# Attention head by head: maxima, exponentials and turns signalled per head, with the router and the late sequences in a new order

## Chip, cores and metric

One Trainium2 chip, one of its cores. The metric is device time in microseconds of one execution of the program. TensorE multiplies (PE in the profile, PEld are its weight loads), VectorE is DVE, ScalarE is ACT, GpSimd is POOL, SyncE is SP.

## The reference

Two layers over x of 8 sequences x 256 tokens x 256 features.

```python
x = x + L0_attn(layernorm(x)) * silu(L0_ffn(layernorm(x)))    # linear attention of 32 heads, int8 feed-forward
xn = layernorm(x)
# layer 1, attention: 16 heads of 16, causal, per sequence
scores = where(causal, (xn @ Wq.T + bq) @ (xn @ Wk.T + bk).T / 4, -inf)      # per head
s = softmax(scores) @ (xn @ Wv.T + bv) @ Wo.T + bo
# layer 1, experts: 8 experts, the two best for each token, and one shared expert
score = sigmoid(xn @ gate_w.T); sel = top_k(score + expert_bias, 2)
g = sum over sel of expert(xn * score) + shared(xn)           # expert: silu(a @ w1.T) * (a @ w3.T) @ w2.T
x = x + s * silu(g)
```

The change lies in layer 1 alone, except for one small buffer.

## The kernel before

The program is three blocks of hand-written instruction streams, one stream for each engine, that meet at semaphores: `normalise`, `linear_attention` (layer 0, until about 692 us) and `layer_one`. All that follows is in `layer_one`.

A sequence is a *batch* b of 8 (`BATCHES`). Its 16 heads are worked in pairs, so a batch has eight *steps* m of one pair each (`TWOS = 8`), and the pairs of the whole program are numbered g = 8 b + m. One pair passes through this loop:

- TensorE, `scores(g)` (L2259, L2263): eight matmuls and two with the causal mask write the scores of both heads into one of two double banks of PSUM, one bank for each head, 384 columns of 512.
- VectorE, `maxima(g)` (L1726, L1727): one reduce over both heads' 256 columns of the second half of the tokens, one over both heads' 128 columns of the first; then `max_done` is raised once.
- ScalarE, `exps(g)` (L2068, L2070): waits for `max_done`, does two exponentials for each head (256 and 128 columns, with row sums), raises `exp_done` once, behind the fourth.
- TensorE, `turns(g)` (L2272): waits for `exp_done`, transposes six blocks of 128x128 into the turn banks, three for each head.
- VectorE, `copy_turns(g)` (L1734): copies both turn banks to SBUF; `turns(g+1)` waits for it.
- TensorE, `product` (L2291), every second step: probabilities times values for two pairs.

In batch 0 `scores(g+1)` stands ahead of `turns(g)` and waits for the exponentials of g (`early`); from batch 1 on `scores(g+2)` stands behind `turns(g)` (`ahead`). Each engine takes its stream in order, so a wait holds all that is behind it.

Around the loop stands the rest. For each batch: `project_qk` of the next batch in two halves at the steps that `later(b)` names, with `queries` on VectorE (L1714) and `keys` on ScalarE (L2040) one step later; `turn_sums` (L2385), `scale_heads` (L1747), `project_out` (L2395) and `finish` (L1755) of the batch before in steps 1 to 3; `invert_sums` (L1742) in steps 4 and 7, which GpSimd's `spread_sums` (L1564) spreads. Bank 0 is shared by `project_qk`, `turn_sums`, `project_out` and the router's `count`.

The router works on VectorE in batch 1, one or two functions behind the maxima of a step: `router_choices` (step 0), `router_best` and half of `router_places` (1), the other half and `router_pairs` (2, with the cast L1818), `router_tiles` (3), `router_rows` (4, from L1852), `router_owners` (5, from L1868). Between pairs and tiles TensorE does `count` (L2304, L2307). Each link raises `route`.

In batches 2 and 3 ScalarE scales token rows for the experts (`scale_rows`, L2086), and GpSimd sends them to memory with indirect DMAs (`send_rows`, L1575), 32 of them. Then come the experts (about 838 to 908 us), 28 units that fill TensorE. They stand between batches 3 and 4 (`CUT = 4`, `AT = 32`).

In batches 4 to 7 the *late sequences* close each batch q of the output: GpSimd fetches its parts with four indirect DMAs (`fetch_parts`, L1584) and adds pairs (`pair_parts`, L1591); VectorE adds the shared part (`sum_parts`, L1887) in step g = `SUMMED[q]`; ScalarE does a tanh (`gate`, L2119) in the same step; VectorE multiplies (`gate`, L1892, and `multiply`, L1898) in the step behind; GpSimd adds x (`add`, L1596) and SyncE stores. `fetch_parts(q)` waits until `gate(q-2)` has freed its buffer.

## Time and profile before

| what | us |
|---|---|
| median of three runs | 1028.65 |
| lowest and highest | 1028.42, 1035.88 |
| the profiled execution | 1032.82 |
| its span, first to last instruction | 1031.1 |
| mean granted TensorE clock in it | 0.985 |

The profile is of one execution; its span is what the rows below are cut from, and the 1.7 us between it and the execution's time lie around it. A granted clock of 1.0 is 2.4 GHz, 0.5 is 1.2 GHz.

### The profile page before, as it was taken

What the parts mean: (1) busy time and instruction counts of PE and PEld (TensorE: products, weight loads), DVE (VectorE), ACT (ScalarE), POOL (GpSimd) and SP (SyncE); (2) the same over time, 40 slices, a digit from 0 to 9 for tenths busy, and PEclk for the clock granted to TensorE, in tenths of its full rate; (3) what the DMA queues carried; (4) which work ended last, traced back from release to release, by engine and by line L of the source; (5) the groups of instructions that cost most, each with busy time, mean ns of one, the idle gap of its engine ahead of it and who ended that gap; (6) DMA issues with size and microseconds to landing.
All of it is one profiled execution on the core that took longest, in us unless ns stands there. A gap on an engine that the chain in (4) does not pass through costs nothing. (4 is left out here: it accounts for less than half of the span.)

```text
span 1031.1 us, 22916 instructions
## 1 busy us (share of the span) xinstructions
PE 976.0 (95%) x7996; PEld 818.7 (79%) x7996; DVE 685.8 (67%) x1606; ACT 564.0 (55%) x1328; POOL 401.5 (39%) x407
## 2 busy tenths in 40 slices
PE   4999999999999999999999999997979989999887
PEld 3888888888888888888888888876757679976664
DVE  6866655665665666656665666789587746668776
ACT  7545545544544554544554555447657846665543
POOL 6425223423432432423422333575435630036651
PEclk9999999999999999999999999999889999999889
DMA  6500100100100100010010000001101235532220
GB/s 214 218 1 1 53 1 1 52 0 0 51 0 0 50 0 0 0 51 0 0 51 0 0 1 2 1 26 58 63 16 47 78 111 181 181 124 83 82 83 21
DMA packets 29036, 49.05 MB, mean 48 GB/s; under 512 B 3293, under 2 KB 23773, under 8 KB 28893
## 3 DMA queue, kind: packets, MB, share of 16 engines
q1 hardware_dynamic: 25899, 39.81, 11.5%
q0 software_dynamic: 3072, 8.39, 2.6%
q8 instruction: 39, 0.64, 0.3%
q14 instruction: 26, 0.21, 0.1%
HBM read 34.43 MB, written 18.87 MB: 52 GB/s over the span
## 5 line engine op out<-in xcount | busy, mean ns | idle before, releaser
L494 POOL TENSOR_TENSOR gated_lo<-gated,gated_hi 128x512 fp32r<-128x512 f32 x63 | 81.7, 1297 | 344.9 <-ACT gated_hi L629 344.9
L725 DVE SCALAR_TENSOR_TENSOR gated<-th,two 128x512 f32<-128x512 f32 x64 | 44.0, 688 | 121.1 <-ACT sq L634 116.8
L742 DVE TENSOR_TENSOR acc<-bank,acc 128x512 f32<-128x512 f32 x128 | 88.1, 689 | 44.4 <-PE bank L1103 42.6
L951 PE MATMUL bank<-xn_hi,w_hi 128*128 128x512 f32 x254 | 107.4, 423 | 0.9 <-ACT q L584 0.9
L705 DVE TENSOR_TENSOR aw<-two,decay 128x256 f32<-128x256 f32 x256 | 106.5, 416 | 1.0 <-PE two L1023 1.0
L951 PE MATMUL bank<-xn_lo,w_hi 128*128 128x512 f32 x254 | 100.6, 396 | 0.0
L951 PE MATMUL bank<-xn_hi,w_lo 128*128 128x512 f32 x254 | 100.4, 395 | 0.0
L1042 PE MATMUL two<-aw,v 128*64 128x256 f32 (+1 forms) x1024 | 97.3, 332 | 0.0
L712 DVE TENSOR_TENSOR q_lo<-q,q_hi 128x512 fp32r<-128x512 f32 x64 | 51.0, 797 | 67.5 <-ACT q_hi L588 67.5
L1042 PEld LDWEIGHTS two<-aw,v 128*64 128x64 f32 x1024 | 63.4, 136 | 27.2 <-DVE aw L706 0.2
L2068 ACT ACTIVATE prob<-two,nmax 128x256 f32<-128x256 f32 x128 | 60.9, 475 | 43.7 <-DVE nmax L1727 43.5
L502 POOL TENSOR_TENSOR ssq<-ssq,sq 128x512 f32<-128x512 f32 x64 | 83.6, 1307 | 0.0
L1734 DVE COPY probT<-two 128x768 f32<-128x768 f32 x64 | 60.9, 951 | 33.0 <-PE two L2272 32.6
L584 ACT ACTIVATE q<-bank 128x512 f32<-128x512 f32 x64 | 38.4, 600 | 71.0 <-PE bank L951 68.5
L1023 PE MATMUL two<-q_hi,k_hi 64*128 64x256 f32 (+1 forms) x512 | 74.7, 288 | 0.0
L1103 PE MATMUL bank<-wo_hi,gated_hi 128*128 128x256 f32 x256 | 73.1, 285 | 1.1 <-DVE gated_lo L732 0.9
L2272 PE MATMUL two<-ident,prob 128*128 128x128 f32 x384 | 57.8, 290 | 16.5 <-ACT prob L2070 15.2
L1103 PE MATMUL bank<-wo_lo,gated_hi 128*128 128x256 f32 x256 | 72.4, 283 | 0.0
L1103 PE MATMUL bank<-wo_hi,gated_lo 128*128 128x256 f32 x256 | 72.1, 282 | 0.0
L706 DVE TENSOR_TENSOR aw<-two,decay 128x128 f32<-128x128 f32 x256 | 72.0, 281 | 0.0
L1023 PE MATMUL two<-q_lo,k_hi 64*128 64x256 f32 (+1 forms) x512 | 71.6, 275 | 0.0
L1023 PE MATMUL two<-q_hi,k_lo 64*128 64x256 f32 (+1 forms) x512 | 71.3, 274 | 0.0
(288 smaller groups left out, 2885.0 us busy)
## 6 DMA issues: line engine op xcount, KB each, us to landing
w_stage<-in_w SPq DMA_DIRECT2D x16, 640.5 KB, 4.9
parts<-xs SPq DMA_DIRECT2D x28, 256.0 KB, 2.2
wqkv<-rows SPq DMA_DIRECT2D x20, 256.0 KB, 2.9
raw<-in_w SPq DMA_DIRECT2D x4, 768.0 KB, 4.7
x<-in_x SPq DMA_DIRECT2D x4, 512.0 KB, 6.0
yg<-parts SPq DMA_DIRECT2D x8, 256.0 KB, 2.8
out<-xo SPq DMA_DIRECT2D x7, 256.0 KB, 2.2
wqkv<-in_wqkv SPq DMA_DIRECT2D x1, 776.0 KB, 9.4
```

The costliest lines, as they stand in the source:

```text
L494: pool.tensor_tensor(gated_lo[:, s % 2, :], gated[:], gated_hi[:, s % 2, :].bitcast(F32), ALU.subtract).then_inc(gated_split, 1)
L502: pool.tensor_tensor(ssq[:, g * GROUP:(g + 1) * GROUP], ssq[:, g * GROUP:(g + 1) * GROUP], sq[:], ALU.add).then_inc(ssq_added, 1)
L705: dve.tensor_tensor(aw[:, j, 0:2 * P], bank[SCORE[j]][:, 0:2 * P], decay[:, head, :], ALU.mult)
L706: dve.tensor_tensor(aw[:, j, 2 * P:3 * P], bank[SCORE[j]][:, 2 * P:3 * P], decay[:, head, 0:P], ALU.mult).then_inc(decayed, 1)
L742: dve.tensor_tensor(part, out[:], part, ALU.add).then_inc(acc_done, 1)
L951: last = pe.matmul(out, a[:, i, c, cols], b[:, c, toks], start=(c == 0 and a is w_hi and b is xn_hi), stop=(c == CH - 1 and a is w_lo))
L1023: part = pe.matmul(bank[SCORE[2 * b + h]][:, o:o + n], a[rows(h), keys:keys + P], m[rows(h), queries], start=(a is k_hi and m is q_hi), st ...
L1042: last = pe.matmul(out, v[:, s // 2 % 2, 2 * b + tile, s % 2, r], cols, start=(tile == 0), stop=(tile == 1))
L1103: last = pe.matmul(out[:, m * HID:(m + 1) * HID], a[:, s % 2, toks], b[i][:], start=(a is gated_hi and b is wo_hi), stop=(a is gated_lo))
L1734: dve.tensor_copy(probT[:, r:r + 2, :], turn_banks()[:, :, 0:3 * P]).then_inc(turn_copied, 1)
L2068: act.activation(prob[:, r, 0:2 * P], s[:, i, 0:2 * P], ACT.Exp, bias=nmax[:, n, 1:2], accum_out=sums[:, 1, h:h + 1])
L2272: last = pe.transpose(bank[6 + i][:, to * P:(to + 1) * P], prob[:, 2 * (g % 2) + i, block * P:(block + 1) * P], ident[:])
```

## The change

`max_done` and `exp_done` are raised once for each head; VectorE does two reduces for each head in place of two for a pair; ScalarE waits for each head's maxima, and `turns` waits for each head's exponentials ahead of its three transposes. All waits that count these semaphores count twice as far. VectorE does the first maxima ahead of the first copy of values.

The router's functions move: places in steps 2 and 3, pairs in step 4, tiles in 6, rows in 7, owners in step 0 of batch 2; the count from step 3 to 5; the projections of batch 2's queries and keys from steps 4 and 6 to 3 and 7, with the wait for the router's tiles on the second instead of the first. `scale_rows` goes by `sent_in`, which spreads 32 rows over the steps 17 to 31. The late sums come in other steps (`SUMMED`), ScalarE's tanh one step behind the sum and VectorE's gate two. GpSimd's sequence of fetches, pairs, adds and spreads is new. A buffer `apart` of 352 bytes in each partition is placed ahead of all later ones and not used.

```diff
--- before.py
+++ after.py
@@ -99,6 +99,9 @@
         row_i = ksb("row_i", [P, 2], I32)
         par = ksb("par", [P, 2], F32)
         bqm = ksb("bqm", [P, 2, CH], F32)
+
+
+        ksb("apart", [P, 88], F32)
         wqkv_in = keep.enter_context(nc.semaphore("wqkv_in"))
         cleared = keep.enter_context(nc.semaphore("cleared"))
         rows_d = nc.dram_tensor("rows", (ROUTED * P, HID), F32, kind="Internal").ap()
@@ -1179,7 +1182,7 @@
 
 
 FIRST = 4
-SUMMED = [AT + after for after in (4, 8, 11, 15, 18, 22, 27, 30)]
+SUMMED = [AT + after for after in (4, 7, 10, 13, 16, 21, 26, 29)]
 
 
 def ahead(g):
@@ -1200,7 +1203,12 @@
 
 def later(b):
 
-    return (6, 7) if b == 0 else (4, 6) if b == 1 else (3, 5)
+    return (6, 7) if b == 0 else (3, 7) if b == 1 else (3, 5)
+
+
+def sent_in(u):
+
+    return 2 * TWOS + 1 + u * (2 * TWOS - 1) // 32
 
 
 def place_of(g):
@@ -1632,35 +1640,35 @@
         fetch_parts(0)
         fetch_parts(1)
         pair_parts(0)
+        pair_parts(1)
         spread_sums(4, 0)
+        fetch_parts(2)
         add(0)
-        fetch_parts(2)
-        pair_parts(1)
         spread_sums(4, 1)
         spread_values(6)
+        pair_parts(2)
+        fetch_parts(3)
         add(1)
-        fetch_parts(3)
-        pair_parts(2)
-        add(2)
-        fetch_parts(4)
         spread_sums(5, 0)
         pair_parts(3)
+        fetch_parts(4)
+        add(2)
         spread_sums(5, 1)
+        pair_parts(4)
+        fetch_parts(5)
+        add(3)
         spread_values(7)
-        add(3)
-        fetch_parts(5)
-        pair_parts(4)
+        fetch_parts(6)
+        pair_parts(5)
         add(4)
-        fetch_parts(6)
         spread_sums(6, 0)
-        pair_parts(5)
+        pair_parts(6)
+        spread_sums(6, 1)
+        fetch_parts(7)
         add(5)
-        fetch_parts(7)
-        spread_sums(6, 1)
-        pair_parts(6)
+        pair_parts(7)
+        spread_sums(7, 0)
         add(6)
-        spread_sums(7, 0)
-        pair_parts(7)
         spread_sums(7, 1)
 
     @block.vector
@@ -1723,9 +1731,10 @@
 
             dve.wait_ge(scored, g + 1)
             s, n = score_banks(g), 2 * g % len(ORDER)
-            dve.tensor_reduce(nmax[:, n:n + 2, 1], s[:, :, 0:2 * P], AX.X, ALU.max, negate=True)
-            dve.tensor_reduce(nmax[:, n:n + 2, 0], s[:, :, 2 * P:3 * P], AX.X, ALU.max, negate=True)\
-                .then_inc(max_done, 1)
+            for i in range(2):
+                dve.tensor_reduce(nmax[:, n + i, 1:2], s[:, i, 0:2 * P], AX.X, ALU.max, negate=True)
+                dve.tensor_reduce(nmax[:, n + i, 0:1], s[:, i, 2 * P:3 * P], AX.X, ALU.max, negate=True)\
+                    .then_inc(max_done, 1)
 
         def copy_turns(g):
 
@@ -1735,7 +1744,7 @@
 
         def invert_sums(b, f):
 
-            dve.wait_ge(exp_done, TWOS * b + TWOS // 2 * (f + 1))
+            dve.wait_ge(exp_done, 2 * TWOS * b + TWOS * (f + 1))
 
             wait(dve, rsum_done, 2 * b - 1 + f)
             heads = slice(f * HH, (f + 1) * HH)
@@ -1943,9 +1952,9 @@
         constants()
         moments(3)
         minus_mean(2)
+        maxima(0)
         values(0)
         layer0_branch(FIRST)
-        maxima(0)
         queries(0, 1)
         minus_mean(3)
         for b in range(BATCHES):
@@ -1988,15 +1997,17 @@
                     router_choices()
                 if b == 1 and m == 1:
                     router_best()
+                if b == 1 and m == 2:
                     router_places(0, TILES // 2)
-                if b == 1 and m == 2:
+                if b == 1 and m == 3:
                     router_places(TILES // 2, TILES)
+                if b == 1 and m == 4:
                     router_pairs()
-                if b == 1 and m == 3:
+                if b == 1 and m == 6:
                     router_tiles()
-                if b == 1 and m == 4:
+                if b == 1 and m == 7:
                     router_rows()
-                if b == 1 and m == 5:
+                if b == 2 and m == 0:
                     router_owners()
                 if m == 4:
                     invert_sums(b, 0)
@@ -2005,7 +2016,7 @@
                 for q in range(BATCHES):
                     if g == SUMMED[q]:
                         sum_parts(q)
-                    if g == SUMMED[q] + 1:
+                    if g == SUMMED[q] + 2:
                         gate(q)
                         if q < BATCHES - 1:
                             multiply(q)
@@ -2054,8 +2065,6 @@
 
         def exps(g):
             b, m = g // TWOS, g % TWOS
-            act.wait_ge(max_done, g + 1)
-
             wait(act, turned, g - 1)
             if g == AT + 1:
                 act.wait_ge(h_turned, PARTS2)
@@ -2065,11 +2074,12 @@
             for i in range(2):
                 n = 2 * m + i
                 h, r = ORDER[n], 2 * (g % 2) + i
+                act.wait_ge(max_done, 2 * g + i + 1)
                 act.activation(prob[:, r, 0:2 * P], s[:, i, 0:2 * P], ACT.Exp, bias=nmax[:, n, 1:2],
                                accum_out=sums[:, 1, h:h + 1])
                 last = act.activation(prob[:, r, 2 * P:3 * P], s[:, i, 2 * P:3 * P], ACT.Exp, bias=nmax[:, n, 0:1],
                                       accum_out=sums[:, 0, h:h + 1])
-            last.then_inc(exp_done, 1)
+                last.then_inc(exp_done, 1)
 
         def copy_heads(b):
             act.wait_ge(pv_done, b + 1)
@@ -2169,11 +2179,11 @@
                     keys(b, 1)
                 if (b, m) in STAGED_AT:
                     high_staged(STAGED_AT.index((b, m)))
-                if 2 <= b < CUT:
-                    for u in range(2):
-                        scale_rows(16 * (b - 2) + 2 * m + u)
+                for u in range(32):
+                    if 2 <= b < CUT and sent_in(u) == g:
+                        scale_rows(u)
                 for q in range(BATCHES):
-                    if g == SUMMED[q]:
+                    if g == SUMMED[q] + 1:
                         gate(q)
         copy_heads(BATCHES - 1)
 
@@ -2210,10 +2220,11 @@
                     pe.wait_ge(lo_done, BATCHES - 2)
                 elif b:
                     pe.wait_ge(s1_done, b - 1)
-                    pe.wait_ge(route, 16)
             else:
                 pe.wait_ge(q_done, 2 * b + 1)
                 pe.wait_ge(k_done, 2 * b + 1)
+                if b == 2:
+                    pe.wait_ge(route, 16)
             toks = slice(b * SEQ, (b + 1) * SEQ)
             for i in range(2):
                 w = slice(i * HID + f * P, i * HID + (f + 1) * P)
@@ -2241,7 +2252,7 @@
             if n % HH == 0:
                 pe.wait_ge(q_done, 2 * b + n // HH + 1)
                 pe.wait_ge(k_done, 2 * b + n // HH + 1)
-            wait(pe, exp_done, scored_before(g))
+            wait(pe, exp_done, 2 * scored_before(g))
             if g == TWOS:
                 for t in range(BT):
                     pe.wait_ge(v_read[t], BATCHES)
@@ -2264,10 +2275,10 @@
             last.then_inc(scored, 1)
 
         def turns(g):
-            pe.wait_ge(exp_done, g + 1)
             wait(pe, turn_copied, g)
 
             for i in range(2):
+                pe.wait_ge(exp_done, 2 * g + i + 1)
                 for to, block in ((0, 2), (1, 0), (2, 1)):
                     last = pe.transpose(bank[6 + i][:, to * P:(to + 1) * P],
                                         prob[:, 2 * (g % 2) + i, block * P:(block + 1) * P], ident[:])
@@ -2299,6 +2310,8 @@
 
             pe.wait_ge(route, 9)
             pe.wait_ge(s1_done, 1)
+            pe.wait_ge(q_done, 5)
+            pe.wait_ge(k_done, 5)
             pe.wait_ge(tabled, 3)
             pe.wait_ge(consts, 7)
             pe.matmul(bank[0][:, 0:TE + EXPERTS], before[:], chosen[:].rearrange("p t e -> p (t e)"), start=True, stop=False)
@@ -2462,7 +2475,7 @@
                         turn_sums(b - 1)
                     if m == 2:
                         project_out(b - 1)
-                if b == 1 and m == 3:
+                if b == 1 and m == 5:
                     count()
                 if b + 1 < BATCHES:
                     if m == later(b)[0]:
```

VectorE in batch 1, steps 2 and 3, before (MAX_INDEX are places, L1818 to L1825 pairs, L1755 is finish):

```order
L1811 MAX_INDEX g<-g 128x8 x8
L1734 COPY probT<-two 128x768
L1726 TENSOR_REDUCE nmax<-two 128x2
L1727 TENSOR_REDUCE nmax<-two 128x2
L1811 MAX_INDEX g<-g 128x8 x8
L1818 CAST topf<-g 128x32
L1822 TENSOR_TENSOR g<-numberf,topf 128x128 x2
L1825 TENSOR_TENSOR chosen<-g 128x128
L1734 COPY probT<-two 128x768
L1755 TENSOR_TENSOR acc<-bank,bo 128x512
```

The same engine after the change, from the places of step 3 to the end of step 4:

```order
L1820 MAX_INDEX g<-g 128x8 x8
L1743 COPY probT<-two 128x768
L1722 TENSOR_SCALAR qm<-bank,par,bqm 128x256 x2
L1735 TENSOR_REDUCE nmax<-two 128x1
L1736 TENSOR_REDUCE nmax<-two 128x1
L1735 TENSOR_REDUCE nmax<-two 128x1
L1736 TENSOR_REDUCE nmax<-two 128x1
L1827 CAST topf<-g 128x32
L1831 TENSOR_TENSOR g<-numberf,topf 128x128 x2
L1834 TENSOR_TENSOR chosen<-g 128x128
L1751 RECIPROCAL rinv<-sums 128x2x8
```

The pairs went from behind the places of step 2 to behind the maxima of step 4, `finish` is no longer behind them, and a pair of heads has four reduces of one column each.

TensorE ahead of the count, before (batch 1, step 3: a turns, the scores of step 5, the count):

```order
L2272 MATMUL two<-ident,prob 128x128 [waits turn_copied,exp_done]
L2272 MATMUL two<-ident,prob 128x128 x5
L2259 MATMUL two<-kT,qm 128x256 [waits exp_done]
L2259 MATMUL two<-kT,qm 128x256
L2259 MATMUL two<-kT,qm 128x128 x2
L2263 MATMUL two<-causal,identb 128x256 x2
L2304 MATMUL bank<-chosen,before 128x136 [waits tabled,consts1,s1_done,route]
```

And after the change (step 5):

```order
L2283 MATMUL two<-ident,prob 128x128 [waits exp_done,turn_copied]
L2283 MATMUL two<-ident,prob 128x128 x2
L2283 MATMUL two<-ident,prob 128x128 [waits exp_done]
L2283 MATMUL two<-ident,prob 128x128 x2
L2270 MATMUL two<-kT,qm 128x256 [waits exp_done]
L2270 MATMUL two<-kT,qm 128x256
L2270 MATMUL two<-kT,qm 128x128 x2
L2274 MATMUL two<-causal,identb 128x256 x2
L2317 MATMUL bank<-chosen,before 128x136 [waits k1_done,tabled,q1_done,consts1,s1_done,route]
```

The turns has a second wait in its middle, and the count, two steps later, waits for the queries and keys that now use the bank ahead of it.

GpSimd in the late sequences, before, from the second and third fetch on (L1584 fetch, L1591 pair, L1564 spread_sums, L1596 add, L1550 spread_values):

```order
L1584 DMA yg<-parts,at_i 128x256 x8
L1591 TENSOR_TENSOR yg<-yg 128x512
L1564 TENSOR_TENSOR rsum<-rinv,one 128x128 x2
L1596 TENSOR_TENSOR xo<-x,gy 128x512
L1584 DMA yg<-parts,at_i 128x256 x4
L1591 TENSOR_TENSOR yg<-yg 128x512
L1564 TENSOR_TENSOR rsum<-rinv,one 128x128 x2
L1550 TENSOR_TENSOR vm<-acc,bv 128x8x16 x4
L1596 TENSOR_TENSOR xo<-x,gy 128x512
```

After the change:

```order
L1592 DMA yg<-parts,at_i 128x256 x8
L1599 TENSOR_TENSOR yg<-yg 128x512 x2
L1572 TENSOR_TENSOR rsum<-rinv,one 128x128 x2
L1592 DMA yg<-parts,at_i 128x256 x4
L1604 TENSOR_TENSOR xo<-x,gy 128x512
L1572 TENSOR_TENSOR rsum<-rinv,one 128x128 x2
L1558 TENSOR_TENSOR vm<-acc,bv 128x8x16 x4
L1599 TENSOR_TENSOR yg<-yg 128x512
L1592 DMA yg<-parts,at_i 128x256 x4
```

The second pair moved ahead of the first spread of sums, and the fetch of batch 2's parts moved ahead of the first add; the next spread of sums stands behind both.

## Rows read from the trace of the kernel before

**Rows 1.** Windows by stage: stretch, its length, busy us (instructions) by engine, PEclk, DMA

```profile
695.00:736.00 41.00, 33.46 (x303) 28.56 (x302) 33.29 (x81) 30.32 (x110) 23.73 (x33) 1.00 0.20 66
736.00:770.00 34.00, 29.09 (x223) 22.15 (x223) 25.65 (x99) 15.81 (x61) 8.05 (x12) 0.80 0.11 36
770.00:832.00 62.00, 55.15 (x528) 41.51 (x527) 44.05 (x80) 48.90 (x178) 40.60 (x53) 1.00 0.18 63
908.00:1031.00 123.00, 106.52 (x919) 77.22 (x917) 91.64 (x156) 65.89 (x280) 61.19 (x71) 0.93 0.25 78
744.00:760.00 16.00, 11.64 (x107) 8.13 (x105) 15.18 (x69) 7.82 (x30) 5.42 (x7) 1.00 0.06 17
```

**Rows 2.** Windows of the four stretches at a low granted clock (same columns)

```profile
736.20:743.30 7.10, 7.03 (x35) 5.95 (x36) 3.16 (x6) 2.31 (x11) 0.39 (x2) 0.53 0.29 108
760.20:767.10 6.90, 6.82 (x53) 4.86 (x54) 5.27 (x18) 4.24 (x14) 0.00 (x0) 0.52 0.03 10
968.30:979.30 11.00, 10.94 (x57) 7.85 (x58) 6.49 (x10) 5.27 (x24) 7.10 (x7) 0.53 0.30 95
995.80:1003.20 7.40, 6.64 (x40) 4.43 (x42) 3.73 (x8) 3.79 (x18) 4.59 (x5) 0.54 0.37 111
```

**Rows 3.** Page, costliest groups: busy, mean ns of one, idle before, releaser

```profile
L2068 ACT ACTIVATE prob<-two,nmax 128x256 f32<-128x256 f32 x128 | 60.9, 475 | 43.7 <-DVE nmax L1727 43.5
...
L1734 DVE COPY probT<-two 128x768 f32<-128x768 f32 x64 | 60.9, 951 | 33.0 <-PE two L2272 32.6
...
L2272 PE MATMUL two<-ident,prob 128*128 128x128 f32 x384 | 57.8, 290 | 16.5 <-ACT prob L2070 15.2
```

**Rows 4.** One line's instructions, L2272 on TensorE from 908 us: releaser, us, times

```profile
  ACT prob L2070: 10.9, 10
```

**Rows 5.** Waits, 700 us to the end: waiter, releaser, us, times, longest

```profile
ACT thy L2119 <- DVE yg L1887: 16.4, 7, 4.8
...
PE two L2259 <- ACT prob L2070: 6.0, 6, 2.2
```

**Rows 6.** Timeline: one pair's maxima and the weight loads of a turns

```profile
801.02 0.68 DVE L1726 TENSOR_REDUCE nmax<-two 128x2 f32<-128x512 f32 x1
801.10 0.64 PEld L2272 LDWEIGHTS two<-ident,prob 128*128 128x128 f32 x6 [0.20 <-issue]
...
801.62 0.42 DVE L1727 TENSOR_REDUCE nmax<-two 128x2 f32<-128x256 f32 x1
```

**Rows 7.** Timeline: the transposes of the sums of batch 4

```profile
941.23 0.47 PEld L2385 LDWEIGHTS bank<-ident,rsum 128*128 128x128 f32 x4
```

**Rows 8.** Timeline around the count of batch 1

```profile
754.10 3.72 POOL L1522 TENSOR_TENSOR w_lo<-raw,w_hi 128x512 fp32r<-128x512 f32 x3 [5.70 <-ACT w_hi L2022]
...
756.73 1.13 DVE L1818 CAST topf<-g 128x32 f32<-128x32 uint32 x1
...
760.28 0.22 PE L2304 MATMUL bank<-chosen,before 128*128 128x136 bf16 x1 [3.45 <-issue]
```

**Rows 9.** Timeline of VectorE: the router's late pieces

```profile
765.84 0.48 DVE L1852 TENSOR_TENSOR g<-g 128x128 f32<-128x128 f32 x2
...
767.80 0.25 DVE L1742 RECIPROCAL rinv<-sums 128x16 f32<-128x16 f32 x1
...
771.79 1.12 DVE L1868 TENSOR_TENSOR g<-numberf,end 128x320 f32<-128x320 f32 x1
...
773.95 0.95 DVE L1734 COPY probT<-two 128x768 f32<-128x768 f32 x1
```

**Rows 10.** One line's instructions: L1575 on GpSimd and L742 on VectorE, ns min/median/max

```profile
L1575 POOL DMA_INDIRECT rows<-xs,at_i x32: 954/960/1249, 782.6 to 832.9; - x32
...
L742 DVE TENSOR_TENSOR acc<-bank,acc x128: 677/692/692, 52.9 to 691.0; 128x512 f32<-128x512 f32 x128
```

**Rows 11.** Timeline: a tanh of the late batches and the turns behind it

```profile
966.07 0.63 ACT L2119 ACTIVATE thy<-yg 128x512 f32<-128x512 f32 x1 [2.28 <-DVE yg L1887]
...
968.36 1.29 PE L2272 MATMUL two<-ident,prob 128*128 128x128 f32 x6 [1.69 <-ACT prob L2070]
```

## The prediction

> **What bounds the kernel now.** I read the page's costliest groups first, then the windows by stage, the list of waits, and the timeline where the windows show something odd. Layer 0 ends near 692 us and the diff leaves its order alone, so all that can move lies behind. There the windows show what TensorE leaves unfilled: 7.5 of 41 us in batch 0, 4.9 of 34 in batch 1, 6.9 of 62 in batches 2 and 3, 16.5 of 123 in batches 4 to 7 [rows 1]. VectorE is next, with 33.3, 25.7, 44.1 and 91.6 us. The reader is to see two more things. From 744 to 760 us, in batch 1, VectorE is busy for 15.2 of 16 us and TensorE for 11.6: VectorE bounds that piece. And four stretches ran at a granted clock of 0.52 to 0.54, nearly wholly at 1.2 of 2.4 GHz [rows 2]. Where TensorE bounds, a stretch D at the lower level holds work that the higher one does in D/2.
>
> The costliest groups name the loop of a pair of heads [rows 3]: ScalarE waited 43.5 us for the maxima, TensorE 15.2 us for exponentials in front of the turns, VectorE 32.6 us for the turns. Of the 15.2, 10.9 lie in batches 4 to 7 [rows 4]. The scores waited another 6.0 us, and ScalarE's tanh 16.4 us for the sums that it reads [rows 5].
>
> **Per head instead of per pair.** In one pair the two reduces start 0.60 us apart and the second lasts 0.42 [rows 6], so the first exponential may start after 1.02 us. By heads it may start after a reduce of 256 columns, 0.42 us as here, less an overlap of 0.08, and one of 128. 256 columns more cost 0.68 - 0.42 = 0.26 us, so 128 fewer make it 0.29. That is 0.63 us: exponentials start 0.4 us earlier where ScalarE waited for maxima. In the turns three of six transposes now run while the second head is still in ScalarE; the six loads take 0.64 us [rows 6], so 0.3 us goes from each wait for an exponential. Together 0.7 us per pair that waits. The matmuls of the turns waited 10 times in batches 4 to 7 [rows 4], about 15 times in all, so 10 us would be the most, and waits shorter than 0.7 give less.
>
> The price is four reduces instead of two: 2 x (0.33 + 0.21) = 1.08 from start to start against 0.60 + 0.34 = 0.94 us, so 0.14 us on VectorE, 64 times, 9 us. It is covered where VectorE waits for the turns, and on the path in batches 0 and 1. Each turns has a wait more on TensorE. The four transposes of the sums carry waits too and began without idle time [rows 7]; the turns show 0.20 us of "issue" [rows 6]. So between 0 and 64 x 0.2 = 13 us; I take 0, as half of the six now hides behind ScalarE where TensorE waits.
>
> By place. Batch 0: the scores' 6.0 us of waits [rows 5] give 0.4 x 5, the reduces take 0.14 x 8. Moving the first maxima ahead of the copy of the values gains nothing, because ScalarE's router exponentials stand in front of exps(0) and need that copy. Gain 1 us, between -1 and 2.5. Batches 2 and 3: of 15.2 - 10.9 = 4.3 us of waits I take half, 2 us, between 0 and 4.3; VectorE idles there 18 of 62 us [rows 1] and hides its part. Batches 4 to 7 come below.
>
> **The router.** Before, places and pairs were crowded into steps 1 and 2, and TensorE's count in step 3 stood for 3.45 us [rows 8]: it waits for the pairs and for finish(0), which VectorE reaches behind both. After it TensorE worked from 760.2 to 767.1 at 0.52 [rows 2]. Now one piece stands in each of steps 1, 2, 3, 4, 6 and 7, and the count in step 5. I walked both queues with the durations of the rows: finish(0) ends near 757.4, and project_qk(2,0), which needs it too, waits some 0.8 us instead of the count's 3.45, 2.65 us gained. The count finds the pairs done, or nearly: 4 us of TensorE's work lie before it from the copy of step 4 on, 4.7 of VectorE's. If the gap goes, the low clock behind it goes: 6.9 / 2 = 3.4 us. The pairs also become cheaper. Their cast of 128x32 took 1.13 us, and it ended as GpSimd's subtracts did, at 754.10 + 3.72 = 757.82, while a reduce over 256 columns takes 0.42 [rows 6, 8]. In step 4 GpSimd stands waiting for the inverse that comes behind the pairs. (The Trainium skill, page "SBUF — State Buffer", section "SBUF: two separate sides", says that VectorE's two-port forms and GpSimd take one port pair for a whole instruction each and the loser blocks: by that rule the cast agrees, and adds and gates of the late batches that now fall together could cost as much each, where I put nothing.)
>
> The other side: the router's rows of step 7 (765.84 to 767.80, 1.96 us), a copy, queries(2,1) with 0.9, maxima with 1.08 and the owners (771.79 to 773.95, 2.16 us) now follow each other on VectorE across the seam of batches 1 and 2 [rows 9]. By my walk the copy of step 1 starts near 778.7 and ends near 779.6, and TensorE, whose next transposes need it, has run dry at 777.1: 2.5 us lost. Sum of the router: 2.65 + 3.4 - 2.5 = 3.5 us; the walk as a whole, which counts VectorE's freed time too, gives 4.4 by step 3 of batch 2. I take 4 us, between 0 (the clock falls in the new gap) and 7.
>
> The sends of rows start one step later in ScalarE's order, yet no later than before if all ahead of them is earlier: 32 of 0.96 us stood between 782.6 and 832.9 [rows 10], so GpSimd has room. The last ones still follow the last exponential, so the tail into the experts moves with the attention. The experts keep their length.
>
> **The late sequences.** The tanh stood directly behind the sum that VectorE does at the end of the same step. At 966.07 it had waited 2.28 us, the exponentials came after it, TensorE stood for 1.69 us [rows 11], and 11 us at 0.53 followed [rows 2]. The stretch from 995.8 has the same pattern. One step later the sum is there: the 16.4 us of ScalarE's waits go. Of TensorE's 10.9 us I take half, less part of VectorE's 32 x 0.14 = 4.5, so 3.5 us; and of the two low stretches (11.0 and 7.4, worth 9.2 us) a little over half, 5 us. Against it: buffers come free a step later, and GpSimd's fetch(2) of four transfers (0.96 us and an issue each [rows 10], some 5 us) now stands ahead of add(0) and spread_sums(4,1). That one ends near 941.4 by my walk; TensorE wanted it at 941.23 [rows 7] and wants it earlier now. 0.5 us lost. Sum 8 us, between 0 and 14.
>
> The 352 bytes of "apart" shift each later buffer. L742 writes to 16 places 128 times and always takes 677 to 692 ns [rows 10], so no row depends on an address and I take 0. The bound is 15 ns on each of VectorE's 1606 instructions, some 2 us on the path either way.
>
> **Sum.** 1 + 2 + 4 + 8 = 15 us off the profiled execution's 1032.8 us: 1017.8. That execution lies 4.2 us above the median of 1028.65; off the median it is 1013.6. Some low stretches may be missing in the median runs, and then less is to be won there: I take 1015.
>
> **Rivals.** (a) The waits change only their name: VectorE, with 9 us more work and the queue at the seam, is what TensorE waits for. For it: 15.2 of 16 us in batch 1, 91.6 of 123 late. Against it: 32.6 us of its own waits for turns. Then only the count's gap and its clock count, less 1: 5 us, 1024. (b) Slower: GpSimd's chain decides. fetch(2) to fetch(5) start a step later; if pair(2) ends after VectorE's step 10 of the second half, the sums wait with the copy of the turns behind them. Four such gaps of 2 us are 8; the two low stretches stay and one more of 11 us comes (5.5); the router gives nothing, since its new gap drops the clock for 7 us, and the heads' gain goes to the reduces: 1028.65 + 13.5 = 1042. Against it: spread_sums and pairs have some 0.6 us to spare in my walk. (The Trainium skill, page "TensorE: Matmul & The Clock Gate", section "HAM oscillation — how this bites in real kernels", says that bursts parted by waits run at half rate again and again; the trace has it both ways: 4.4 us unfilled from 744 to 760 at 1.00, and 1.69 us ahead of a stretch at 0.53.) (c) All does what it says, and each low stretch but the first goes: 2.5 + 4 + 7 + 14 = 27 us, 1001.
>
> **Chances.** Forecast 0.60 (its own range 1008 to 1020), (a) 0.23, (b) 0.07, (c) 0.10. About 1%, 10.3 us, is what a measurement of this kernel tells from no change. Below 1018.4 lie most of the forecast and all of (c), 0.67; (a), and the forecast's upper end are within 1%, 0.27; (b) and its like above, 0.06. The range for eight in ten, 1004 to 1026, leaves out (b) and the better half of (c).
>
> **What would show it.** Right: under 1 us before the count and no low clock behind it; ScalarE's waits for maxima near 25 instead of 43.5 us; the tanh's wait for the sum near 0; fewer than four low stretches; VectorE busy 7 to 9 us longer. Wrong: a wait of turns for VectorE's copy over 3 us in the first steps of batch 2, with the clock falling; sums that wait for GpSimd; "issue" before the fourth transpose; layer 0 ending at another time.

## The result and the profile after

The changed kernel takes 1020.60 us (median of five executions, 1019.97 to 1028.25) against 1031.27 us of five executions of the kernel before (the three of the table above and two more). The ratio is 0.9897, 95% interval 0.9863 to 0.9931: 10.6 us less. Executed again later, it took 1021.62 us against 1032.38, ratio 0.9888 (0.9849 to 0.9927). The forecast was 1015, range 1004 to 1026. In short: about half of the gain is the late sequences' and the unused buffer's, the other half is more time at full clock, of which no single edit is shown to be the source; the signals per head and the router's new order add nothing that could be measured, and the clock moves the time from one execution to the next by more than any part gives.

The profiled execution took 1025.3 us with a span of 1023.6 and a mean granted clock of 0.985, the clock of the profiled execution before, so the two traces can be laid side by side. First busy time and instructions by engine, from the page of the changed kernel:

```profile
span 1023.6 us, 23039 instructions
...
PE 973.3 (95%) x7996; PEld 820.1 (80%) x7996; DVE 695.5 (68%) x1734; ACT 563.7 (55%) x1328; POOL 403.6 (39%) x407
```

VectorE has 128 instructions and 9.7 us more than the 685.8 us of before. Where the 7.5 us between the spans come from is read from the starts of copy_turns(g) on VectorE; I call it copy g. The table has the starts of copy 0 and the time between copies, and in brackets for how many us of it TensorE stood at the lower granted clock. The third row is a second profiled execution of the changed kernel (e9 below):

| kernel (span) | copy 0 | 0 to 7 | 7 to 20 | 20 to 31 | 31 to 32 (experts) | 32 to 63 (late) |
|---|---|---|---|---|---|---|
| before (1031.1) | 702.80 | 36.7 (3.0) | 53.7 (10.7) | 35.3 (0) | 85.9 (0) | 107.3 (17.1) |
| changed (1023.6) | 699.60 | 35.3 (1.3) | 52.6 (10.0) | 34.9 (0) | 89.8 (6.8) | 101.9 (10.2) |
| changed again (1021.1) | 699.39 | 35.5 (2.0) | 50.6 (6.8) | 34.9 (0) | 89.5 (6.8) | 101.9 (10.2) |

So 3.2 us were there before layer 1's first copy, 1.4 us came in batch 0, 1.1 in batch 1 with its seam, 0.4 in batches 2 and 3; the experts took 3.9 us longer, and batches 4 to 7 gave 5.4. Two of these six numbers the prediction had at nothing: layer 0 and the experts. The second execution agrees but for batch 1, where no low stretch came before the seam: 3.1 us gained there instead of 1.1.

The stretches at the lower clock, from the windows of the changed kernel (columns as in [rows 1]):

```profile
697.40:700.80 3.40, 3.40 (x19) 3.40 (x18) 3.00 (x7) 2.24 (x10) 1.07 (x1) 0.52 0.00 0
734.00:738.00 4.00, 4.00 (x24) 3.44 (x23) 3.20 (x10) 2.65 (x13) 0.26 (x1) 0.60 0.27 106
775.70:782.50 6.80, 6.80 (x36) 4.46 (x35) 2.88 (x8) 5.23 (x20) 5.28 (x6) 0.50 0.24 84
830.60:837.40 6.80, 6.13 (x22) 5.55 (x23) 3.10 (x8) 0.77 (x2) 0.05 (x1) 0.52 0.37 116
966.80:977.00 10.20, 10.20 (x53) 7.29 (x53) 6.84 (x16) 5.47 (x25) 6.59 (x10) 0.50 0.29 91
```

Before there were four, 32.4 us in sum [rows 2]. Now there are five, 31.2 us in sum. The one behind the count and the one from 995.8 are gone; one just ahead of copy 0, one at the seam of batches 1 and 2 and one at the head of the experts are new.

The waits of layer 1's loops, from 700 us to the end, and the one of the turns for the copy before the change:

```profile
ACT prob L2078 <- DVE nmax L1736: 45.6, 31, 4.9
...
PE two L2283 <- DVE probT L1743: 10.7, 12, 2.3
...
PE two L2270 <- ACT prob L2080: 2.0, 4, 1.4
...
PE two L2283 <- ACT prob L2080: 1.0, 4, 0.4
```

```profile
PE two L2272 <- DVE probT L1734: 1.2, 1, 1.2
```

TensorE's turns waited 15.2 us for exponentials [rows 3] and now 1.0; but they wait 10.7 us for VectorE's copy of the previous pair, where it was 1.2. The tanh's 16.4 us [rows 5] are gone from the list. ScalarE's waits for the maxima stayed where they were, 45.6 us against 43.5. TensorE's transposes of the sums waited 3.9 us for GpSimd, where they had waited 1.7.

The count, and the cast ahead of it on VectorE, which answer to [rows 8]:

```profile
757.20 0.17 DVE L1827 CAST topf<-g 128x32 f32<-128x32 uint32 x1
...
758.28 0.23 PE L2317 MATMUL bank<-chosen,before 128*128 128x136 bf16 x1
```

The 3.45 us are gone (by one line's instructions 0.3 us are left), and the cast takes 0.17 instead of 1.13 us. The gain is paid for at the seam. TensorE and VectorE around the first steps of batch 2:

```profile
772.50 0.60 PE L2398 MATMUL bank<-ident,rsum 128*128 128x128 f32 x4
774.96 0.87 PE L2283 MATMUL two<-ident,prob 128*128 128x128 f32 x6 [1.86 <-DVE probT L1743]
775.76 1.65 PE L2270 MATMUL two<-kT,qm 32*128 32x256 f32 x8
...
779.32 3.57 PE L2408 MATMUL bank<-w_out,oT 128*128 128x256 f32 x8
782.73 0.82 PE L2283 MATMUL two<-ident,prob 128*128 128x128 f32 x6
```

```profile
772.43 0.48 DVE L1877 TENSOR_TENSOR g<-numberf,end 128x320 f32<-128x320 f32 x1
...
773.78 0.25 DVE L1889 SCALAR_TENSOR_TENSOR shift<-mv,scale 128x16 f32<-128x16 f32 x2
773.96 0.95 DVE L1743 COPY probT<-two 128x768 f32<-128x768 f32 x1
...
783.59 0.96 DVE L1743 COPY probT<-two 128x768 f32<-128x768 f32 x1 [4.45 <-PE two L2283]
```

The owners stand in front of the copy that starts at 773.96, TensorE is dry (has nothing it may do) for 1.86 us, and at 775.7 its clock falls for 6.8 us. The eight matmuls of project_out then take 3.57 us (1.99 at full clock, at 942.47), and VectorE waits 4.45 us for the turns behind them.

In the late batches two of the eight gates are long. First VectorE, then GpSimd:

```profile
940.56 2.07 DVE L1901 SCALAR_TENSOR_TENSOR gy<-thy,yg 128x512 f32<-128x512 f32 x1
...
943.28 0.95 DVE L1743 COPY probT<-two 128x768 f32<-128x768 f32 x1
...
961.56 2.81 DVE L1901 SCALAR_TENSOR_TENSOR gy<-thy,yg 128x512 f32<-128x512 f32 x1
```

```profile
939.16 1.70 POOL L1558 TENSOR_TENSOR vm<-acc,bv 128x128 f32<-128x128 f32 x4
940.83 1.25 POOL L1599 TENSOR_TENSOR yg<-yg 128x512 f32<-128x512 f32 x1
...
961.84 0.76 POOL L1572 TENSOR_TENSOR rsum<-rinv,one 128x128 f32<-128x128 f32 x2
962.55 1.26 POOL L1599 TENSOR_TENSOR yg<-yg 128x512 f32<-128x512 f32 x1
```

The median of the eight gates is 0.655 us. These two end at 942.63 and 964.37, 0.55 and 0.56 us after the GpSimd sums that end at 942.08 and 963.81: they stood until those were through. Each was held through GpSimd instructions that began after it, at 940.83, 961.84 and 962.55. That is 1.4 + 2.2 = 3.6 us on VectorE straight ahead of copies 42 and 48, whose steps took 6.16 and 5.54 us instead of 4.03 and 3.95; TensorE waited 2.27 us at 966.02, and its clock fell at 966.8. (The Trainium skill, page "SBUF — State Buffer", section "SBUF: two separate sides", has the loser of the shared port pair block for the winner's whole instruction; the ends of these two gates agree with it.)

### The profile page after: what moved, and what is told of

Its sections match the earlier page's. It is cut to its first block and busy times, and to the rows that moved or that the text cites. A ratio compares the mean times of both kernels' runs of the same rounds, so it can differ in the third digit from the quotient of the medians.

```text
span 1023.6 us, 23039 instructions
## 1 busy us (share of the span) xinstructions
PE 973.3 (95%) x7996; PEld 820.1 (80%) x7996; DVE 695.5 (68%) x1734; ACT 563.7 (55%) x1328; POOL 403.6 (39%) x407
## 5 line engine op out<-in xcount | busy, mean ns | idle before, releaser
L2078 ACT ACTIVATE prob<-two,nmax 128x256 f32<-128x256 f32 x128 | 60.8, 475 | 46.8 <-DVE nmax L1736 45.6
L1592 POOL DMA_INDIRECT yg<-parts,at_i x32 | 32.0, 999 | 99.5 <-DMA parts<-xs 82.9
```

The source lines that it names most:

```text
L2078: act.activation(prob[:, r, 0:2 * P], s[:, i, 0:2 * P], ACT.Exp, bias=nmax[:, n, 1:2], accum_out=sums[:, 1, h:h + 1])
```

## The experiments

The change has four parts: the buffer "apart"; the signals per head (maxima, exps, turns, and the first maxima's place); the router's order with count, later(1) and the sends; and the late sequences. Each was put alone on the kernel before, then some were taken off the changed kernel. Medians differ by chance, since each execution stands for another time at the lower clock: 63 executions of the kernel before, beside the experiments, ran from 1028.1 to 1042.3 us. So three things are given: the ratio to the kernel before, the sections of the one profiled execution, and for a whole set the mean of span times mean granted clock (**the product**), which is the span with half of the low time taken off. It is 1013.2 us before and 1007.1 in the changed kernel (11 executions), with 36.0 and 26.5 us at the lower clock. The clock is given to 0.001, so one execution's product is good to 0.5 us.

**e1_apart.**

```diff
+        ksb("apart", [P, 88], F32)
```

> The kernel before with the unused buffer 'apart' and nothing else. Theory P (where the tiles lie in memory sets the pace of layer 0, and the new buffer moves them): layer 0 ends near 688.3 us instead of 692.0, the same 0.06 us earlier in each of its 64 steps as in the changed kernel, and the whole takes about 3.6 us less, near 1027.5 against 1031. Rival N (the 3.6 us were a difference between two executions or belong to some other edit): layer 0 ends at 692.0 and the time moves by less than 1 us.

Measured: 1029.60 us, ratio 0.9988 (0.9959 to 1.0016), too coarse for 3 us. The product is 1011.7, 1.5 us under before's (standard error 0.5); beside the late sequences the buffer is worth 3.5 (1006.7 in e5 against 1010.2 in e4, error 0.6). The trace is clearer: copy 0 starts at 699.59, and two other sizes tell what kind of effect it is.

**e11_apart_double, e12_apart_half.**

```diff
-        ksb("apart", [P, 88], F32)
+        ksb("apart", [P, 176], F32)     (e12: [P, 44])
```

> The kernel before with an 'apart' of 176 numbers instead of 88. Theory A (any shift of layer 0's tiles away from where they stood helps): copy 0 at 699.6 again. Rival B (it is a matter of particular places, and 704 bytes more bring another one): copy 0 between 699.6 and 703 or beyond, at 702.8 if the places are as good as before.

> The kernel before with an 'apart' of 44 numbers instead of 88. Theory A (any shift helps): copy 0 at 699.6. Rival B (particular places): another time, 702.8 if as before; what gains would be seen in the mean duration of the 512-column matmuls of layer 0 (423, 395 and 395 ns before; 420, 395 and 391 with 88 numbers).

Measured: copy 0 at 703.75 and 703.72 (one execution each, 1029.62 and 1035.15 us). That is 1 us later than the 702.80 of no buffer; the three experiments without one have 702.52 to 702.77, the eight traces with 88 numbers 699.1 to 699.6. These two ran on another chip than the first experiments; the two traces with 88 numbers from that chip have 699.39 and 699.30. So B: it is a matter of particular places. Groups of layer 0's 512-column matmuls, 60 to 680 us, the kernel before first, then e1:

```profile
L951 PE MATMUL bank<-xn_hi,w_lo 128*128 128x512 f32 x238 | 94.1, 395 | 0.0
...
L951 PE MATMUL two<-xn_lo,w_hi 128*128 128x512 f32 x120 | 47.5, 396 | 0.0
```

```profile
L954 PE MATMUL bank<-xn_hi,w_lo 128*128 128x512 f32 x238 | 93.1, 391 | 0.0
...
L954 PE MATMUL two<-xn_lo,w_hi 128*128 128x512 f32 x119 | 46.3, 389 | 0.0
```

The six groups of them are 1 to 7 ns shorter per matmul, by their counts 238 x (3 + 1 + 4) + 120 x (7 + 4 + 5) ns, 3.8 us. Groups of 256 columns moved too, both ways and by 1 to 3 ns. TensorE has next to no gaps in layer 0, so its matmuls are where the 3.2 us come from. e11 and e12 have 396 ns again in the first of these rows. Which of their operands profits was not tried.

**e2_heads.**

```diff
-            dve.tensor_reduce(nmax[:, n:n + 2, 1], s[:, :, 0:2 * P], AX.X, ALU.max, negate=True)
...
+            for i in range(2):
+                dve.tensor_reduce(nmax[:, n + i, 1:2], s[:, i, 0:2 * P], AX.X, ALU.max, negate=True)
...
+                act.wait_ge(max_done, 2 * g + i + 1)
...
+                last.then_inc(exp_done, 1)
...
+                pe.wait_ge(exp_done, 2 * g + i + 1)
```

> The kernel before with maxima, exponentials and turns signalled head by head, and the first maxima moved; old sequences, no 'apart'. Theory A (the new signals remove TensorE's waits for ScalarE everywhere, and the sequences only place the late work): TensorE's 25 us of waits of the turns for exps in the late batches nearly go, batch 0 gains 1.4 us, the late batches about 3, 4 to 5 us in all. Rival B (TensorE then waits for VectorE's copies instead, because VectorE has 9 us more to do): waits of the turns for copy_turns of some 15 us appear and the whole changes by -2 to +2 us.

Measured: 1033.17 us, ratio 0.9999 (0.9967 to 1.0030). From 908 us on:

```profile
ACT thy L2119 <- DVE yg L1888: 25.4, 8, 6.6
...
PE two L2272 <- ACT prob L2070: 7.6, 8, 2.5
```

B holds in the time. The expectation counts the waits of the matmuls and of the weight loads together: from 908 us on those for exponentials fell from 25.1 to 9.7 us, so they did not nearly go, and 11.2 us of waits for copies came, where there had been none. Batch 0 gained 1.0 us of A's 1.4. VectorE is later with the sum, the tanh waits 25.4 instead of 16.4 us, and the exponentials behind it hold TensorE. The product is 2.9 us under before's and the low time 6.8 us over it, 42.8 us: what the product gains, the clock takes.

**e3_router.**

```diff
-    return (6, 7) if b == 0 else (4, 6) if b == 1 else (3, 5)
+    return (6, 7) if b == 0 else (3, 7) if b == 1 else (3, 5)
...
+                if b == 1 and m == 7:
                     router_rows()
...
+                if b == 2 and m == 0:
                     router_owners()
...
-                if b == 1 and m == 3:
+                if b == 1 and m == 5:
                     count()
```

> The kernel before with the router's steps, count, the later projections of batch 1 and the sends at their new places; signals by pairs. Theory A (the new router order is a gain inside batch 1 that is given back at the seam to batch 2, since copies 16 to 19 wait behind the finer work, the product and project_out): start of copy 15 up to 5 us earlier, start of copy 20 within 1.5 us of before, the whole -2 to +1 us, and no change in the experts stage. Rival B (the order is worth the 4 us of the prediction and the signals take it away again): copy 20 some 4 us earlier, the whole 4 us less. Rival C (rows leave one pair later and the experts wait for them): the stretch between copy 31 and copy 32 grows by 2 us or more by a longer wait of the first experts' rows, not by the granted clock.

Measured: 1033.18 us, ratio 0.9997 (0.9968 to 1.0026). Copies 7 to 15 take 31.6 us instead of 36.4, copies 15 to 20 take 20.2 instead of 17.3, 2.0 us kept by copy 20, which starts 2.7 us earlier than before: more than A's 1.5, less than B's 4. In the time nothing is left of it, as A has it. Behind copy 20 the clock fell from 801.6 to 808.4 and from 835.6 to 842.4, where it had not before: copies 20 to 31 and the experts took 2.7 us more each. A's unchanged experts don't hold, but C is out: the experts' 2.7 us go with 6.8 us at the lower clock.

**e4_late.**

```diff
-SUMMED = [AT + after for after in (4, 8, 11, 15, 18, 22, 27, 30)]
+SUMMED = [AT + after for after in (4, 7, 10, 13, 16, 21, 26, 29)]
...
-                    if g == SUMMED[q] + 1:
+                    if g == SUMMED[q] + 2:
                         gate(q)
```

with ScalarE's gate one step later and GpSimd's new order. These three were not taken apart.

> The kernel before with the new SUMMED, the gates one pair later and GpSimd's new late sequence; signals by pairs. Theory A (the late gain of 5.4 us is that of the sequence: tanh no longer holds the exponentials up): the 16.4 us of ScalarE's waits of thy for the fetched rows go, the late batches gain 4 to 6 us and so does the whole. Rival B (without the signals per head TensorE stays behind the exponentials, and the sequence alone gives little): thy's waits go all the same, but TensorE's waits of turns for exps from 908 us on stay above 20 us and the whole gains under 2 us.

Measured: 1026.20 us, ratio 0.9938 (0.9910 to 0.9966), the largest gain of any part. The tanh's waits are gone, copies 32 to 63 take 102.4 us instead of 107.3, and TensorE's turns waited 4.2 us for exponentials and 3.6 for copies, against 10.9 and none in [rows 4], with the signals by pairs. Two gates are long here, 1.15 and 1.63 us, and the multiply behind the second took 2.00. A.

**e5_apart_late.** Both edits of e1 and e4.

> The kernel before with the buffer 'apart' and the late sequences, and neither the signals per head nor the router's new order. Theory S (these two parts carry the whole gain, and the signals and the router's order are worth nothing in sum): layer 0 ends near 688.3 us, the late stretch from copy 32 to copy 63 is near the 102.4 us of the late sequences alone, and the whole is 9 to 10 us under the kernel before, as the changed kernel or within 2 us of it, near 1022. Rival J (the signals are worth something only beside the late sequences): 6 us under the kernel before at most, and the changed kernel is 3 us or more faster.

Measured: 1025.68 us, ratio 0.9937 (0.9901 to 0.9974). The mean is 1026.7 (standard error 1.5), that of the changed kernel 1022.1 (0.9). The sections are as S has them, layer 0 early and 102.3 us late, and the product is 1006.7, no more than the changed kernel's 1007.1. But it stood 36.4 us at the lower clock instead of 26.5. So the time speaks for J, though not by J's mechanism: the difference lies in the clock. That the signals and the router's order bring it isn't shown: e4, with neither, stood 28.7 us at the lower clock.

**e6_no_heads and e7_no_router.** The changed kernel without the diff of e2, and without that of e3.

> The changed kernel with maxima, exps and turns by pairs again and the first maxima at their old place. Theory S (the signals per head only turn waits for exps into waits for copies, and cost VectorE 9 us more): within 2 us of the changed kernel, VectorE's busy time back at 686 us, and TensorE's waits of turns for exps again where there are now waits for copy_turns. Rival J (signals matter once the rest is out of the way): 3 us or more slower than the changed kernel, and the late stretch 2 to 4 us longer than its 101.9.

> The changed kernel with the router's steps, count, the later projections of batch 1 and the sends at their old places. Theory S (what batch 1 gains by the new router order is given back at the seam): copy 7 to copy 15 near 36 us instead of 30.7, copy 15 to copy 20 near 17 instead of 22.0, their sum within 1.5 us of the changed kernel's 52.6 when each low-clock stretch is taken off at half its length, and the whole within 2 us of the changed kernel. Rival R (the router order is worth its 2 to 4 us beside the signals): 2 us or more slower, and the sum 55 or more by the same reckoning.

Measured: e6 1024.92 us, ratio 0.9924 (0.9897 to 0.9952), mean 1024.3 (error 1.3); e7 1023.65 us, ratio 0.9895 (0.9866 to 0.9925), mean 1022.5 (1.2). Neither can be told from the changed kernel's 1022.1 (0.9), though for e6 J's 3 us aren't ruled out by the time. Its late section speaks against J: 99.5 us with 6.8 us at the lower clock, against 101.9 with 10.2. In e6 the late turns wait 4.2 us for exponentials and 3.6 for copies; in the changed kernel 0.4 and 6.8. By the reckoning of the expectation copies 7 to 20 take 47.1 us in e7 and 47.6 in the changed kernel: S for the router.

**e8_pair_maxima.**

```diff
-            for i in range(2):
-                dve.tensor_reduce(nmax[:, n + i, 1:2], s[:, i, 0:2 * P], AX.X, ALU.max, negate=True)
...
+            dve.tensor_reduce(nmax[:, n:n + 2, 1], s[:, :, 0:2 * P], AX.X, ALU.max, negate=True)
+            dve.tensor_reduce(nmax[:, n:n + 2, 0], s[:, :, 2 * P:3 * P], AX.X, ALU.max, negate=True)\
+                .then_inc(max_done, 2)
```

> The changed kernel with the maxima of both heads by one reduction again (two instead of four per pair), exps and turns still head by head. Theory V (VectorE is what TensorE's turns now wait for, so its 9 us of extra work are on the path for a part): VectorE's busy time is 9 us less, the 16.7 us of TensorE's late waits of turns for copy_turns fall by 2 us or more, and the whole is 1 to 3 us faster than the changed kernel. Rival E (the early first maximum is what lets the exponentials start, and the extra work is beside the path): the exponentials start 0.3 us later in each pair, and the whole is 1 to 2 us slower.

Measured: 1022.13 us, ratio 0.9896 (0.9868 to 0.9925), mean 1021.9 (0.8): the changed kernel's time. VectorE has 5.7 us less to do (689.8), the late turns wait 4.7 us for copies instead of 6.8 (13.3 instead of 16.7 with their weight loads). Neither V nor E shows in the time: the split of the maxima is worth nothing either way.

**e9_changed_again.** No edit.

> The changed kernel once more, unchanged, on the chip and in the hour of the runs beside it. It has five timed executions so far, from 1020.0 to 1028.3 us. Theory L (the executions differ by how long TensorE stands at its lower clock and by nothing else): product of span and mean granted clock 1007.4 within 1 us in each execution, the time between 1018 and 1029, copies 0, 15 and 63 at places that differ from the first profile only by half the difference of the low-clock stretches. Rival D (something else drifts): the product moves by more than 2 us between executions, or layer 0 ends at another time than 688.3.

Measured: 1021.62 us; products from 1005.5 to 1007.8, clocks from 0.985 to 0.990, copy 0 at 699.39. L's bound of 1 us was too tight, and the 2.3 us between the products are over D's 2 as well; with a clock given to 0.001 they decide for neither. Half of the low time is an estimate of its cost, for where TensorE bounds. Over the 63 executions before, 1 us more at the lower clock went with 0.4 us more span, in the 11 of the changed kernel with 0.6.

**e10_turns_only.** e7 with the edit of e8.

> The late sequences, 'apart', exps and turns head by head, but maxima by pairs and the router's order as before. Theory C (the useful parts add up): product of span and clock near 1006, as without the router's order, VectorE's busy time near 688, the time 1 to 2 us under the changed kernel, near 1021. Rival O (nothing but the clock's share is left to win, and it comes as it likes): within 1.5 us of the changed kernel.

Measured: 1024.05 us, ratio 0.9895 (0.9851 to 0.9939), mean 1022.6 (1.6), product 1007.4. The median is 2.4 us above e9's, beyond O's 1.5, but the means (e9 1021.5, error 1.0) can't be told apart. C's 1021 isn't shown either: no version here beats the changed kernel measurably.

## Why the prediction came out as it did

The time is inside the range and 5.6 us above the point. It lies just outside the forecast's own 1008 to 1020, and nearer to rival (a)'s 1024 than to 1015. Of 15 us forecast off the profiled execution 7.5 came. The sum of the steps that the prediction named came to 8.3 us. It is luck that this is near the 7.5: 3.2 us of layer 0 and 3.9 us of the experts, neither forecast, nearly cancel. By its own steps:

- **"The 352 bytes of 'apart' ... I take 0."** Failed. They give 3.2 us (e1; e11 and e12 show that it is this size that does it). "No row depends on an address" was read from VectorE's adds [rows 10]; the instructions that do depend are TensorE's matmuls of layer 0, which that row can't show, and the bound of 2 us was taken on VectorE's path alone.
- **Batch 0, 1 us.** The trace has 1.4. But e1 and e4, with batch 0's order as before, have 35.6 and 35.7 us there against 36.7, as their clock stayed up. With half the low time off, 35.2 became 34.7: 0.5 us. VectorE's 9 us were right (9.7).
- **Router, 4 us.** Each piece was near: the count's gap 3.45 to 0.3 us (0.8 forecast), no low clock behind it, the cast back to 0.17, the dry spell at the seam 1.86 us (2.5 forecast). What failed is the line that put the clock in the new gap at the lower end of the range only: it fell there, 6.8 us, 3.4 us lost. 3.1 + 3.4 - 1.9 - 3.4 = 1.2; the trace has 1.1 by copy 20, the second one 3.1. All 14 traces agree on the exchange. Copies 15 to 20 took 19.0 to 22.0 us, 3.4 to 6.8 of them at the lower clock, in the five with the router's new order, and 16.4 to 17.3 us with none in the nine with the old; copies 7 to 15 took 28.6 to 31.6 against 35.7 to 36.9. By copy 20 the new order is 2.0 us ahead in the mean, the experts then take 1.5 us more (88.9 against 87.4), and e3 and e7 show no difference in time.
- **Late sequences, 8 us.** Mis-sized: 5.4 us in the trace, 4.9 with this part alone (e4). The tanh's waits went as said, and one of two low stretches: 3.4 us of the 5 for the clock. That leaves 2.0 us of the 3.0 for waits and the fetch. The gates beside GpSimd, where "I put nothing", are the largest cost that the trace shows beside the sum: 3.6 us on VectorE. No run has the late sequences without them, so how much of the shortfall they are isn't shown.
- **Batches 2 and 3, 2 us of waits.** 0.4 us.
- **"The experts keep their length."** Failed in the trace: 3.9 us longer, with 6.8 us at the lower clock at their head. No instruction of it moved. TensorE had two gaps ahead of it, in the changed kernel and before:

```profile
829.06 0.66 PE L2398 MATMUL bank<-ident,rsum 128*128 128x128 f32 x4 [1.65 <-POOL rsum L1572]
...
831.26 0.69 PE L2372 MATMUL two<-ident,prob 128*128 128x128 f32 x2 [1.55 <-DVE prob L1784]
```

```profile
834.72 0.65 PE L2385 MATMUL bank<-ident,rsum 128*128 128x128 f32 x4 [1.38 <-POOL rsum L1564]
...
836.92 0.44 PE L2359 MATMUL two<-ident,prob 128*128 128x128 f32 x2 [1.55 <-DVE prob L1775]
```

  Their length doesn't decide: with 1.72 and 1.55 us in e2 the clock stayed, with 1.31 and 1.55 in e1 it fell. (The Trainium skill, page "TensorE: Matmul & The Clock Gate", section "HAM oscillation — how this bites in real kernels", has bursts of matmuls parted by waits fall back to half rate again and again; the seam agrees in all five traces of the new order, and this place has it both ways.) The window of e1, where nothing in layer 1 is edited, shows that no edit there is needed for it:

```profile
832.10:835.50 3.40, 3.40 (x16) 3.22 (x16) 1.64 (x4) 0.77 (x2) 0.00 (x0) 0.50 0.59 183
```

- **ScalarE's waits for maxima "near 25 instead of 43.5".** Failed, 45.6. In batches 4 to 7 they rose from 19.3 to 27.7 us as the tanh's waits went; ahead of them they fell from 24.2 to 17.9. The signals alone bring them from 42.6 us (from 700 us on) to 32.8 (e2), the late sequences alone to 51.1 (e4): with the tanh out of the way ScalarE comes to the maxima sooner and waits there. So they are no gauge of the signals.
- **Rival (a), waits change only their name,** was half true: 14.2 us of waits for exponentials became 9.5 us of waits for copies, and the signals alone gain nothing in time (e2).
- **The other signs.** "Fewer than four low stretches" failed: five in the first trace of the changed kernel, four in the second. Of the signs of being wrong, layer 0 ended 3.6 us earlier, the sums waited 3.9 us for GpSimd instead of 1.7, and at the seam the turns waited for the copy, though 1.86 us and not over 3, with the clock falling. The "issue" time of the turns' weight loads stayed as it was, 3.0 us against 3.4.

Over all executions the mean span fell from 1031.2 to 1020.4 us, 10.8 us: 6.1 in the product, of which 3.2 are layer 0's, and the rest, 4.7, in the clock. The product's part is carried by the buffer and the late sequences, since e5 with these two alone has 1006.7. Of the clock's part it isn't shown which edit brings it: the low time is 28.7 us with the late sequences alone (e4, standard error 1.5) and 36.4 with the buffer beside them (e5, 3.6), and e6 and e7 say that neither the signals nor the router's order is needed for most of it.

## What to carry to other kernels

Where short waits make the clock fall, a stall removed at one place is paid back if another opens, as the 1.86 us at the seam here: rank a new order by its longest dry spells of TensorE, and count each as its length and the low stretch that may follow; the length alone doesn't tell whether it will. A sum that another engine must finish should not stand directly ahead of the instruction that consumes it; the late sequences, which move the consumers a step back and give GpSimd another order, gave more here than all finer signals. Test a moved buffer by itself, however idle it looks.

## What the runs showed of the hardware

- The place of tiles in memory set the pace of layer 0's 512-column fp32 matmuls: 395 against 391 ns and 396 against 389 ns, 3.2 us over the layer, with 352 bytes of shift; 176 and 704 bytes gave 396 and 397 ns in these two groups.
- The changed kernel stood between 20 and 37 us (clock 0.990 to 0.982) at the lower clock from one execution to the next. In e1, whose layer 1 has the order of before and starts 3.2 us sooner, the stretches at 736 and 760 us [rows 2] are gone, and others lie at 753.6 (10.1 us long) and 832.1.
- TensorE dry for the same 1.90 us, waiting for VectorE's copy, was followed by either clock: ahead of 968.26 in e4 by 10.2 us at the lower one, ahead of 963.96 in e6 by none.
- A VectorE operation with two inputs in SBUF stood still for as long as GpSimd ran sums back to back: 2.07 and 2.81 us instead of 0.65.
